# Two expert numbers by one register load, without the run-time assertion, in a mixture-of-experts block

**Trace summary.** The page is one execution under the profiler, slowest core; times in us unless marked ns, Lnnn a source line. Parts: engine busy times, 40 slices in busy tenths (PEclk is TensorE's granted clock), DMA queues, the critical chain, the costliest instruction groups (busy, mean ns, idle before and its releaser), DMA issues. The chain is left out here.

```text
span 1543.9 us, 30240 instructions
## 1 busy us (share of the span) xinstructions
PE 1403.4 (91%) x9668; PEld 951.4 (62%) x9668; DVE 1030.4 (67%) x2784; ACT 775.7 (50%) x1317; POOL 641.6 (42%) x679
## 2 busy tenths in 40 slices
PE   4899999999978769999999999999698999999997
PEld 4777888888856622333333333333277888888886
DVE  5665636465788768888788788786167564444667
ACT  4412666555225524676566566567451245655530
POOL 3371342776645460222222222223235407077665
PEclk9999999999989967999999999999789999999999
DMA  7651566887325920353334343200131228488873
GB/s 257 206 225 63 177 203 194 265 255 234 109 62 167 240 86 1 54 70 45 43 43 64 45 60 43 42 3 2 43 104 66 96 82 249 151 261 254 248 232 109
DMA packets 159211, 198.94 MB, mean 129 GB/s; under 512 B 18180, under 2 KB 132440, under 8 KB 159064
## 3 DMA queue, kind: packets, MB, share of 16 engines
q1 hardware_dynamic: 140632, 146.67, 36.3%
q0 software_dynamic: 18432, 50.36, 10.4%
HBM read 105.21 MB, written 91.49 MB: 127 GB/s over the span
## 5 line engine op out<-in xcount | busy, mean ns | idle before, releaser
L1629 ACT ACTIVATE attn_prob<-attn_b_ps 128x1024 f32<-128x1024 f32 (+3 forms) x352 | 303.7, 870 | 204.1 <-PE attn_b_ps L1835 202.8
L506 POOL DMA_INDIRECT xs_dram<-ffn_xn,ffn_index x192 | 190.1, 990 | 244.9 <-DVE ffn_index L783 188.6
L1815 PE MATMUL attn_a_ps<-k_rows,q_rows 96*128 96x512 bf16 (+3 forms) x768 | 246.3, 349 | 23.7 <-DVEq L1667 7.3
L520 POOL DMA_INDIRECT ffn_gathered<-ys_dram,ffn_index x192 | 196.6, 1024 | 85.0 <-issue 54.9
L1680 DVE CUSTOM_DVE_ANT_0 attn_scored<-attn_a_ps,mask_wide 128x384 bf16<-128x384 f32 (+2 forms) x384 | 202.8, 556 | 42.8 <-PE attn_a_ps L1815 36.7
L1569 POOL TENSOR_SCALAR_AFFINE_SELECT attn_prob<-attn_prob 128x512 f32<-128x512 f32 x128 | 81.1, 635 | 347.8 <-ACT attn_prob L1629 345.5
L827 DVE TENSOR_TENSOR ffn_xs_lo<-ffn_xt_ps,ffn_xs_hi 128x512 fp32r<-128x512 f32 x144 | 97.8, 679 | 155.9 <-ACT ffn_xs_hi L597 155.2
L1685 DVE TENSOR_REDUCE attn_max_a<-attn_a_ps 128x1 f32<-128x512 f32 (+1 forms) x272 | 180.7, 688 | 29.1 <-PE attn_a_ps L1815 24.4
L1859 PE MATMUL attn_o_ps<-attn_prob,attn_v_now 128*17 128x256 f32 (+1 forms) x2560 | 188.2, 367 | 0.0
L1835 PE MATMUL attn_b_ps<-q_rows,k_rows 98*128 98x512 bf16 (+3 forms) x768 | 187.1, 332 | 0.3 <-ACT attn_prob L1629 0.3
L1815 PEld LDWEIGHTS attn_a_ps<-k_rows,q_rows 96*128 96x128 bf16 x768 | 69.5, 98 | 190.0 <-DVE attn_max_a L1685 70.4
(11 more groups left out here) (212 smaller groups left out, 2673.8 us busy)
## 6 DMA issues: line engine op xcount, KB each, us to landing
ffn_xs<-xs_dram SPq DMA_DIRECT2D x138, 256.0 KB, 3.5
ys_dram<-ffn_y SPq DMA_DIRECT2D x138, 256.0 KB, 2.7
xs_dram<-ffn_y SPq DMA_DIRECT2D x16, 768.0 KB, 11.2
qk_parts<-proj_cut SPq DMA_DIRECT2D x32, 384.0 KB, 3.1
k_rows<-qk_parts SPq DMA_DIRECT2D x96, 128.0 KB, 4.7
q_rows<-qk_parts SPq DMA_DIRECT2D x96, 128.0 KB, 7.2
ffn_w_stage<-in_L_ffn_w_dram SPq DMA_DIRECT2D x64, 128.0 KB, 2.5
x_res<-in_L_attn_x_dram SPq DMA_DIRECT2D x4, 1024.0 KB, 8.1
```

What stands on the lines that cost most here:

```text
L506: pool.indirect_dma_start(xs_dram[(b + 1) % 2], bass.IndirectOffsetOnAxis(index[:, b, i, k:k + 1], 0), xn[:, b % 2, i, :], None, bounds_ch ...
L520: pool.indirect_dma_start(gathered[:, t % G_RING, k, :], None, ys_dram[b], bass.IndirectOffsetOnAxis(index[:, b, i, k:k + 1], 0), bounds_c ...
L1629: act.activation(prob[PROB[kt]][:, h:h + heads, prob_at(kt, kt * P):prob_at(kt, S)], b_ps[:, slot, :].rearrange("p (h t) -> p h t", h=head ...
L1815: ins = pe.matmul(a_ps[:, bank, i * keys:end], q_rows[q][0:SROWS, h0 + i, qt * P:(qt + 1) * P], k_rows[q][0:SROWS, h0 + i, first:first + k ...
```

**Timings so far.**

- median of 3 runs: 1549.98 us (1546.42 to 1551.6)
- the profiled execution: 1546.45 us, span of the profile 1543.9 us
- TensorE, matmuls (PE): 1403.4 us busy, 91% of the span
- TensorE, weight loads (PEld): 951.4 us, 62%
- VectorE (DVE): 1030.4 us, 67%
- ScalarE (ACT): 775.7 us, 50%
- GpSimd (POOL): 641.6 us, 42%
- mean granted clock of TensorE: 0.961

**Computes.**

```python
x = x + 0.5 * ffn(layernorm(x), gate_w, w1, w3, w2)
x = x + attention(layernorm(x), WQ, bQ, WK, bK, WV, bV, WO, bO)
x = x + 0.5 * ffn(layernorm(x), gate_w, w1, w3, w2)

def ffn(x, gate_w, w1, w3, w2):          # 16 experts, top 4, inner width 128
    probs = softmax(x @ gate_w.T)
    topk_w, topk_idx = top_k(probs, 4)
    topk_w = topk_w / sum(topk_w)
    scores = the weights scattered to [tokens, 16]
    g = einsum('th,ehi->tei', x, w1)
    u = einsum('th,ehi->tei', x, w3)
    expert_out = einsum('tei,eih->teh', silu(g) * u, w2)
    return einsum('teh,te->th', expert_out, scores)
```

**Modification.** For each slot tile of a pair the kernel before loads one expert number from SBUF to a register and asserts at run time that it lies between 0 and 15. The changed kernel loads the numbers of the pair (one or two) by one call of the function that loads several values, for TensorE alone, and leaves the run-time assertion out; the bounds are still given to the compiler.

```diff
                 if p == 0:
                     pe.wait_ge(expert_ready, b)
-                return [pe.value_load(expert_of[0:1, b % 2, 2 * p + j:2 * p + j + 1], min_val=0, max_val=E - 1)
-                        for j in range(tiles_of(n))]
+                t = tiles_of(n)
+                return nc.values_load_multi_w_load_instructions(
+                    expert_of[0:1, b % 2, 2 * p:2 * p + t], [mybir.EngineType.PE], min_val=0, max_val=E - 1,
+                    skip_runtime_bounds_check_because="a count of comparisons, at most E - 1 by a minimum on VectorE")[1]
```

**Forecast.** TensorE was taken to bound the slot pairs of both expert layers, with nearly all load time hidden behind queued matmuls. From 1550 us, 7.8 us of issue waits go and 1 us comes back: 1543 us, range 1535 to 1551.

**Effect.** Faster: a run takes 1.2% less time than it did.

The changed kernel takes 1527.18 us (median; 1523.55 to 1534.91) against 1550.06 us, a ratio of 0.9876 with a 95% interval from 0.9853 to 0.9899: 19 us less, give or take 4, where 7 us were forecast. (The two medians by themselves lie 22.9 us apart, at the edge of that interval.)

What follows compares the result with a forecast made beforehand.

Steps and rivals of the forecast that it cites:

- TensorE itself bounds those stretches: Slot pairs of both expert layers: TensorE sets the time, busy 97.25 and 96.52 us of 100.
- 7.8 us of idle time less 1 us that comes back: TensorE's activation transposes: 7.8 us of issue waits nearly vanish, about 1 us returns as waits for VectorE.
- Idle time at the next instruction, 7.8 us: Activation transposes behind the loads: 17 waits put down to issue, 7.8 us in all, are what shows.
- nearly vanish: Activation transposes: the 17 issue waits, 0.46 us in the mean, nearly go with 0.6 us less ahead of them.
- about 1 us would come back: Activation transposes: about 1 us returns as waits for VectorE's activation product, which already ends 2.1 us of them.
- The sequencer's time for the loads of a pair: TensorE's sequencer, pair of two tiles: 942 ns before; one load of about 0.30 to 0.35 us after.
- 0.6 us forecast: TensorE's sequencer at the loads: 0.6 us a pair goes, some 85 us in all, nearly all hidden behind matmuls.
- The assumption that the operation of 151 ns belongs to the assertion: Load line on TensorE's sequencer: the 151 ns register operation was taken to be the assertion's comparison.

**Why the prediction was wrong: the sequencer, not the matmuls, paced the pairs.**

**What was predicted.** A faster kernel, by 7 us to 1543 us, with a range down to 1535 us. It took 1527.18 us, 1.24% less than before (ratio 0.9876, 95% interval 0.9853 to 0.9899). The direction was right; the term of the sum that stands for the gain, 7.8 us of idle time less 1 us that comes back, was almost three times too small.

**The step that failed: "TensorE itself bounds those stretches".** The prediction read this from a busy share of 97% and concluded that nearly all of the loads' time is hidden behind queued matmuls. It is not. In the kernel before, the sequencer of TensorE needed 1.33 us a pair for two loads with their comparison and assertion and, in the median, 1.76 us for everything else of the pair (issuing the matmuls, the address registers, the waits), 3.09 us in all; the pairs' median period was 3.14 us. The matmuls alone need 2.93 us for a full pair, from its first transpose to that of the next: in the trace after, that is the shortest such distance, and a quarter of the full pairs take no more. It is made up of 12 matmuls of the up projection at 0.12 us, 4 input transposes and 2 of the activations at 0.11 us, and 4 parts of the down projection at 0.22 us (these rounded distances add up to 2.98 us). So the sequencer was the slower of the two by some 0.16 us a pair. In 119 of 142 pairs TensorE's queue had run dry when the sequencer came out of the loads: the transposes behind them started under 0.16 us after the sequencer's wait ahead of them. The change takes 0.73 us of sequencer time out of each pair, its cycle falls below that of the matmuls, and only the part down to 2.93 us can be gained. That is the gain: 21.9 us over the 144 pairs in the two traces, 0.15 us a pair. The median period went from 3.14 to 2.99 us.

**Why the busy share hid it.** A matmul of the up projection is shown for 0.28 us and starts 0.12 us behind the one before. A gap of up to 0.16 us at a turn is therefore covered by the shown duration of the last matmul, and the parts of the down projection, shown for 0.38 us at a distance of 0.22 us, cover as much. Between 200 and 300 us the busy time was 97.25 us before and 97.48 us after, but 696 matmuls ran before and 726 after. The Trainium skill warns of this in "Perfetto Trace Analysis", section "Identifying the Most-Contended Engine": the busy share of the matmuls isn't a good measure of how close TensorE is to its limit, because its instructions are pipelined, and the arithmetic rate and the busy share of the weight loads are to be used instead. The traces agree: the weight loads went from 87.75 to 90.32 us in the same 100 us.

**Idle time at the next instruction, 7.8 us, as the measure of what is exposed.** The prediction took as its gain the 7.8 us that the profile puts down to issue ahead of the transposes of the activations. This is the second form of the same error. It is what is left of the gaps after the shown durations have covered their share. It did fall, to 1.6 us, so "nearly vanish" was right, but the distances from start to start fell by 19 us at this turn and by 8 us within the down projection, and 8 us came back at the turns to the next pair. The forecast that about 1 us would come back, as waits for VectorE's activation product, had both the size and the place wrong: in idle time some 3 us came back, and as waits for the slots' input and for VectorE's remainder.

**The sequencer's time for the loads of a pair, forecast as 0.94 us before and up to 0.35 us after.** Both were too low, because only the durations of the records were summed. Between them lie gaps for which no record stands: from the first load to the wait behind them it is 1.33 us. And a load of two numbers isn't as cheap as one: 539 ns against 302 ns, so that 0.60 us stay. That the difference came out near, 0.6 us forecast and 0.73 us measured, is luck. The Trainium skill has a cost for each register ("Runtime: NRT & Kernel Launch", section "Instruction fetch mechanics": about 200 ns a register even in bulk, told of loads from HBM); here, with the numbers in SBUF, the second one adds 237 ns.

**What the gain is made of.** Leaving out the assertion is enough for all of it. With the assertion left out and the loads kept single the kernel took 1529.23 us, ratio 0.9872 [0.9847, 0.9898]. Merging alone is enough for about three quarters: with the loads merged and the assertion kept the kernel took 1534.70 us, ratio 0.9909 [0.9886, 0.9933]. The trace shows an assertion of 18 ns and a comparison of 151 ns; in the sequencer's time the two assertions of a pair are worth 1.33 - 0.74 = 0.59 us. The assumption that the operation of 151 ns belongs to the assertion was right: with the assertion it went.

**That the time answers to the whole of the sequencer's work** is shown by the series of kernels, all with the same matmuls, which differ only in the loads and assertions and, in one, in their place:

| kernel | sequencer at the loads, median us | the same, sum of 144 pairs, us | sequencer for the rest of a pair, median us | both stretches of pairs, us |
|---|---|---|---|---|
| one asserted load more | 2.25 | 326 | 1.73 | 586.5 |
| two asserted loads ahead of the up projection | 1.43 | 215 | 1.75 | 498.3 |
| before | 1.33 | 198 | 1.76 | 475.4 |
| merged load, asserted | 1.18 | 178 | 1.80 | 461.9 |
| two loads, no assertion | 0.74 | 121 | 2.19 | 457.7 |
| after | 0.60 | 104 | 2.36 | 453.5 |

The time at the loads and the rest always add up to the pair's period, so their sum alone proves nothing. What tells is that the rest stays at 1.73 to 1.80 us in the first four kernels, whatever the loads take: there it is the sequencer's own work. In the last two it grows to 2.19 and 2.36 us, and with the time at the loads it makes 2.93 and 2.96 us, the matmuls' own time for a pair: there the sequencer waits for TensorE's work.

From 326 to 178 us of the sequencer's time 84% shows in the stretches (148 and 124.6 us); from 178 to 104 us only 11% (74 and 8.4 us). The bend lies between 0.74 and 1.33 us a pair, and the working puts it at 2.93 - 1.76 = 1.17 us. The place of the loads is no way out: ahead of the up projection instead of behind it they made the kernel slower, ratio 1.0129 [1.0099, 1.0159], and the gap stood in front of the up projection. Of the 23 us by which its stretches of pairs grew 17 us are longer loads, whose cause stays open; the last two rows of the table differ too little to be told apart by the kernels' times.

**Off the path.** The kernel's span fell by 18.7 us in the profiled executions, the pairs by 21.9 us. The first pairs began 3.8 us sooner and the part between the layers took 7.0 us longer, 4.3 us of it in the attention. Neither lies where the change acts. The granted clock goes with both: between the stretches TensorE had 1.2 instead of 2.4 GHz for 109 us before and 123 us after, and ahead of the first pair for 6.8 us before and 3.4 us after. In the six kernels' traces the attention takes 553.0, 553.2, 556.5, 557.3, 557.8 and 558.6 us with 65, 69, 75, 76, 80 and 81 us of it at 1.2 GHz, in the same order. So the 4.3 us are most likely the clock's and not the change's; why the clock differed is open, and no run set it.

**What to carry to other kernels.**

Count the sequencer's work of a loop as a rival to the engine's: take the time from the first register instruction to the next issue, with the gaps between records, add the rest of the cycle, and compare with the sum of the matmuls' distances from start to start. Where the engine's first instruction behind register work starts as soon as the sequencer has issued it (here 0.11 us behind the wait), the queue had run dry, and where that is so in most rounds of the loop the sequencer sets the pace, whatever the busy share says. There a run-time assertion in the loop is not free, and saving pays only until the sequencer is faster than the engine. A second test is to change the register work alone: the rest of the sequencer's cycle stays as long as it was while the sequencer sets the pace, and grows once it doesn't.

**What the runs showed of the hardware.**

- A register load from SBUF on TensorE's sequencer took 302 ns for one number and 539 ns for two (medians), so merging two loads saved little: 0.14 us of the 0.74 us that the sequencer spent at them.
- A run-time assertion, shown as a comparison of 151 ns and an assertion of 18 ns, cost 0.29 us of the sequencer's time.
- The same loads took longer at another place or with one more beside them: 112.0 instead of 92.8 us in sum for 282 of them ahead of the up projection, and one more asserted load in each pair added 0.92 us, where half of the 1.33 us for two is 0.66 us. Why is open.
- At the start of the loads 10 to 11 matmuls of the up projection were still to start (medians of both kernels), about 1.2 us of work: that was all the cover that the loads had. The Trainium skill gives TensorE a queue of 64 instructions ("Advanced Engine Details and Errata", section "Engine Queue Depths"), so by that figure it is the order of the work, with the sequencer only just ahead, and not the queue's room that kept the cover short; no run here filled the queue on purpose.
